# Squares of one unit's GELU rows on ACT, another place for the pair loads, and another spacing of the weight tiles

### Which function is being tuned?

```python
xn  = layernorm(x)
# attention: 16 heads of 64
q   = xn @ q_w.T + q_b
xd  = conv1d(xn, conv_w, stride=2, width=3) + conv_b
k, v = xd @ k_w.T + k_b, xd @ v_w.T + v_b
att = softmax(q @ k.T * scale) @ v @ out_w.T + out_b
# feed-forward: 1024 -> 4096 -> 1024
def ternary_linear(x, w):
    alpha = mean(abs(w))
    w_t   = sign(w) * (abs(w) > 0.5 * alpha)
    rms   = sqrt(sum(x * x)) / sqrt(d)
    return (x / (rms + 1e-8)) @ w_t.T
h   = gelu(ternary_linear(xn, w_up))
y   = x + att + ternary_linear(h, w_down)
```

### What does the change do?

Five things are edited. The weight sums inside the cycles stand 1.3 cycles apart and not 1.6, and the cycles that are kept free of tiles are 38 to 43 of each 64 and not 7 to 12. The load of the next pair is issued at cycle 33 of a pair and not at cycle 2. The multiply of the first unit's squares (31 blocks) is an ACT instruction, in a cycle before the addition, with two buffers `hsq`; the other units keep theirs on DVE. The first down projection may begin 7 cycles before the last conversion and not a cycle after it, and its first group waits for each converted tile by itself. The spreading matmuls `r1` come ahead of the two `thr` matmuls. `dg` and `bcf` share memory with `tb`.

```diff
-    if 7 <= _at % (CPB * NQT) < 13:
-        _at += 13 - _at % (CPB * NQT)
+    if 38 <= _at % (CPB * NQT) < 44:
+        _at += 44 - _at % (CPB * NQT)
     JOB_AT.append(int(_at))
-    _at += 1.6 if _j < NTERN + 8 else 1.2
+    _at += 2.0 if _j == NTERN - 1 else 1.3 if _j < NTERN + 8 else 1.2
...
-WORK = [("thr", 0, 0, 1), ("thr", 0, 1, 1), ("r1", 0, 0, NB)]
+WORK = [("r1", 0, 0, NB), ("thr", 0, 0, 1), ("thr", 0, 1, 1)]
...
             elif kind == "dn0" and u == 0:
-                ready = JOB_AT[-1] + 1
+                ready = JOB_AT[-1] - 7
...
-    dg = sb("dg", [128, QTS], BF16)
-    bcf = sb("bcf", [128, QTS], BF16)
+    dg, bcf = tb[:, 0:QTS], tb[:, QTS:2 * QTS]
...
-    hsq = sb("hsq", [128, QTS], F32)
+    hsq = [sb(f"hsq{i}", [128, QTS], F32) for i in range(2)]
...
-            if c % (CPB * NQT) == 2 and c // (CPB * NQT) + 1 < G:
+            if c % (CPB * NQT) == 33 and c // (CPB * NQT) + 1 < G:
                 pair(c // (CPB * NQT) + 1)
...
+        def square(fc):
+
+            if fc >= 3:
+                s.wait_ge(v_acc, fc - 1)
+            s.wait_ge(a_g, fc // BAT + 1)
+            s.activation(hsq[fc % 2][:, :], hT[:, fc * QTS:(fc + 1) * QTS], AF.Square).then_inc(a_sq, 1)
...
+            for fc in range(1, FG):
+                if c == SQUARES[0, fc] - 1:
+                    square(fc)
...
-                v.tensor_mul(hsq[:, :], h, h).then_inc(v_sq, 1)
-                v.wait_ge(v_sq, n - u)
-                v.tensor_add(hacc[:, :], hacc[:, :], hsq[:, :]).then_inc(v_acc, 1)
+                if u == 0:
+                    v.wait_ge(a_sq, fc)
+                else:
+                    v.tensor_mul(hsq[fc % 2][:, :], h, h).then_inc(v_sq, 1)
+                    v.wait_ge(v_sq, n - u - FG + 1)
+                v.tensor_add(hacc[:, :], hacc[:, :], hsq[fc % 2][:, :]).then_inc(v_acc, 1)
...
-                if u == 0:
-                    t.wait_ge(v_tern, NTERN)
...
+                        if u == 0 and i == 0:
+                            t.wait_ge(v_tern, 32 + fc + 1)
```

More of the change, by code:

```diff
@@ L290, in build_nc @@
     p_f, v_f = sem("p_f"), sem("v_f")
-    v_dg, d_xf, v_xf, a_g, v_sq, v_acc = (sem(n) for n in ("v_dg", "d_xf", "v_xf", "a_g", "v_sq", "v_acc"))
+    v_dg, d_xf, v_xf, a_g, a_sq, v_sq, v_acc = (
+        sem(n) for n in ("v_dg", "d_xf", "v_xf", "a_g", "a_sq", "v_sq", "v_acc"))
     a_l2, a_e2, v_rms, v_r2 = (sem(n) for n in ("a_l2", "a_e2", "v_rms", "v_r2"))
@@ L1170, in bank @@
                 return pF[r % 2]
[L1172 to L1176, removed]
             def spread_r1(u):
@@ L1188, in feed_forward @@
             yield from spread_r1(0)
+            for wi in range(2):
+                t.wait_ge(v_asum, wi + 1)
+                t.matmul(bank("thr", 0, wi)[:, 0:1], ones_sq[:, :], asum[:, NTERN + wi:NTERN + wi + 1],
+                         start=True, stop=True).then_inc(p_f, 1)
+                yield
             for u in range(NOWN):
```

### What did one profiled run look like?

The page is one execution under the profiler, slowest core; times in us unless marked ns, Lnnn a source line. Parts: engine busy times, 40 slices in busy tenths (PEclk is TensorE's granted clock), DMA queues, the critical chain, the costliest instruction groups (busy, mean ns, idle before and its releaser), DMA issues.

```text
span 1876.2 us, 27293 instructions; the slowest of 8 cores (1852.6 to 1876.2 us)
## 1 busy us (share of the span) xinstructions
PE 1716.3 (91%) x8252; PEld 655.8 (35%) x8252; DVE 993.7 (53%) x1390; ACT 1356.2 (72%) x1460; POOL 119.0 (6%) x132
## 2 busy tenths in 40 slices
PE   3799999978998878899999999999999999999999
PEld 1344445422222321233333333333333333333334
DVE  6674878645587889723125752126742126642333
ACT  3565776438987767877877888888888779878750
POOL 1010112100000000010010000010000100000000
PEclk9777899988999998899999999999999999999999
DMA  9974465897444434601200021101001200040027
GB/s 245 241 234 150 155 230 173 250 308 244 157 141 157 132 99 147 207 26 48 92 30 4 1 90 43 37 26 71 4 33 42 93 26 4 4 121 24 30 84 292
DMA packets 62433, 210.77 MB, mean 112 GB/s; under 512 B 6260, under 2 KB 22644, under 8 KB 58584
## 3 DMA queue, kind: packets, MB, share of 16 engines
q1 hardware_dynamic: 41592, 155.15, 26.1%
q0 software_dynamic: 14176, 41.29, 7.4%
q10 hardware_dynamic: 6528, 12.58, 1.8%
HBM read 167.72 MB, written 49.68 MB: 116 GB/s over the span
## 4 chain that ended last, share of the span: by engine, by line
PE 60%; DVE 13%; DMA 10%; issue 9%; ACT 5%; SPq 1%; DVEq 1%; ACTq 0%; POOL 0%; POOLq 0%
PE pw L1159 19%; PE pw L1147 12%; PE pw L1222 12%; PE pw L1197 7%; DMA xbuf<-wupT 3%; ACT ptw L695 3%; PE pw L1268 3%; DMA twb<-wdnT 3%; PE pw L1092 2%; PE pw L1080 2%; DVE hsq L964 2%; PE pw L1106 2%; DMA qwT_sb<-qwT 2%; DMA xbuf<-x_rot 2%; DVE tb L902 2%
## 5 line engine op out<-in xcount | busy, mean ns | idle before, releaser
L695 ACT ACTIVATE ptw<-pw 128x1024 bf16<-128x1024 f32 x1024 | 984.3, 1036 | 279.1 <-PE pw L1149 278.2
L1159 PE MATMUL pw<-ptw,kvw 128*128 128x512 bf16 x2048 | 561.3, 389 | 19.6 <-DVE rawb L913 14.5
L1147 PE MATMUL pw<-qg,kvw 64*128 64x512 bf16 x1024 | 360.8, 386 | 32.1 <-ACT ptw L695 20.3
L1149 PE MATMUL pw<-qg,kvw 64*128 64x512 bf16 x1024 | 366.9, 391 | 0.0
L1197 PE MATMUL pw<-xf,wup 128*128 128x512 bf16 x1024 | 254.0, 386 | 28.3 <-DVE stage L984 27.1
L1222 PE MATMUL pw<-wdn,hT 128*128 128x512 fp8e4 x1024 | 265.3, 381 | 8.8 <-DVE stage L984 5.6
L1159 PEld LDWEIGHTS pw<-ptw,kvw 128*128 128x128 bf16 x2048 | 151.5, 98 | 282.0 <-issue 186.3
L1147 PEld LDWEIGHTS pw<-qg,kvw 64*128 64x128 bf16 x1024 | 88.5, 93 | 367.3 <-issue 351.9
L984 DVE COPY stage<-pw 128x512 f32<-128x512 f32 x128 | 86.8, 687 | 129.8 <-PE pw L1197 129.0
L1197 PEld LDWEIGHTS pw<-xf,wup 128*128 128x128 fp8e4 x1024 | 100.1, 99 | 157.2 <-issue 43.8
L912 DVE COPY denb<-pw 64x512 f32<-64x512 f32 x32 | 22.2, 693 | 244.0 <-PE pw L1159 243.9
(11 more groups left out here) (90 smaller groups left out, 1333.2 us busy)
## 6 DMA issues: line engine op xcount, KB each, us to landing
xbuf<-x_rot SPq DMA_DIRECT2D x15, 2048.0 KB, 12.2
twb<-wdnT SPq DMA_DIRECT2D x60, 512.0 KB, 4.6
xbuf<-wupT SPq DMA_DIRECT2D x32, 512.0 KB, 11.1
twb<-wupT SPq DMA_DIRECT2D x32, 512.0 KB, 4.6
vp_sc<-vst POOLq DMA_DIRECT2D x16, 768.0 KB, 10.0
kvw<-vp_sc SPq DMA_DIRECT2D x7, 1536.0 KB, 12.0
kt_sc<-kst POOLq DMA_DIRECT2D x16, 512.0 KB, 7.6
twb<-x_rot SPq DMA_DIRECT2D x16, 512.0 KB, 3.7
```

Source lines behind the costliest of these rows:

```text
L695: s.activation(PTW[n % NPT][:, :], pW[n % 2][:, :], AF.Exp, bias=0.0, scale=SCALE).then_inc(a_e, 1)
L1147: t.matmul(pW[n % 2][:, 0:QTS], k_tile[0:64, kc * 128:(kc + 1) * 128], q_tile[0:64, col:col + QTS], start=True, stop=True)
L1149: t.matmul(pW[n % 2][:, 512:512 + QTS], k_tile[64:128, kc * 128:(kc + 1) * 128], q_tile[64:128, col:col + QTS], start=True, stop=True).the ...
L1159: ins = t.matmul(pAV[hd][:, 0:QTS], vg[(blk // NQT) % 2][:, c + hd * 64:c + hd * 64 + 128], PTW[n % NPT][:, hd * 512:hd * 512 + QTS], star ...
```

### What were the times without the change?

| | us |
|---|---|
| median of 3 runs | 1867.7 |
| lowest, highest | 1864.49, 1873.05 |
| the profiled execution, its own time | 1877.71 |
| its span (core 7, the slowest; granted clock 0.954) | 1876.2 |
| spans of the other cores | 1852.6 to 1866.7 |
| busy PE, ACT, DVE | 1716.3, 1356.2, 993.7 |

### What was predicted before the run?

It took PE as the limit from 1200 to 1400 us, and DVE or its waiters as costing time in the conversions before. Gains of 10 + 6 = 16 us, less a few for ACT's waits, gave 14 us: 1853 us, range 1837 to 1868.

### Did it help?

Run time went down by 0.77%.

| | before | after |
|---|---|---|
| median of all runs, us | 1868.12 (6 runs) | 1856.32 (6 runs) |
| profiled execution, its own time, us | 1877.71 | 1853.72 |
| its span, us | 1876.2 | 1852.2 |
| spans of all cores, us | 1852.6 to 1876.2 | 1847.1 to 1852.2 |
| busy PE, ACT, DVE, us | 1716.3, 1356.2, 993.7 | 1683.2, 1369.5, 973.2 |

The time is 0.9923 of before, with a 95% interval of 0.9894 to 0.9952: faster by some 14 us. The profiled execution of before was a long one, 10 us above its median, so the two spans differ by more than the kernels do; the ratio decides.

What follows compares the result with a forecast made beforehand.

Steps and rivals of the forecast that it cites:

- PE's idle time ahead of 800 us is DVE's doing: From 650 to 750 us, among the conversions, about 32 us are lost to DVE or what waits for it.
- half of the multiplies' 21 us is won, 10 us: Among the conversions, 31 multiplies (21 us) leave DVE's path for ACT; half is counted as gain, 10 us.
- some 23 cycles fewer without filler: Down projection may begin at cycle 119, not 142; PE idles 0.2 to 0.4 us per cycle without feed-forward matmuls: 5 to 8 us.
- few us for new waits of ACT: ACT's new waits on DVE's sums take a few us off the 16 us gain, leaving 14 us.
- The way to the other side: ACT holds exponentials back behind squares waiting for DVE's addition: 25 us on the path against 6 won, 1887 us; slower 0.10.

### Why was the prediction right, and where its terms were off?

The main cause of the measured gain is that the 31 multiplies of the squares left DVE, which paces the stretch of the conversions. With the change's order of the small matmuls and its shared buffers alone the kernel took 1.0031 of the time before; with the squares on ACT besides, and nothing else, it took 0.9950: 0.8%, 15 us. With the rest of the change present it was the same, 1.0003 with the squares on DVE and 0.9923 with them on ACT.

Point by point:

- That PE's idle time ahead of 800 us is DVE's doing: right as far as it was tested. In cycles 80 to 128, where most squares stand, with the same 578 matmuls, moving the squares took the stretch from 164.6 to 148.1 us (medians over the cores), while DVE's busy time fell from 141.9 to 125.5.
- That half of the multiplies' 21 us is won, 10 us: the mis-sized term. It measured 15 us. Left out altogether, neither on DVE nor on ACT, the multiplies give 1.0031 to 0.9926, or 19.6 us: nearly the whole of their time lay on the path. ACT gives back 4.5 us of that. Half was a guess where the rows had an answer: with DVE busy for 88 of 100 us, there was little idle time in which its work could have been free.
- That some 23 cycles fewer without filler (the feed-forward's matmuls, dealt out to the attention's cycles) give 6 us, from 0.2 to 0.4 us of idle PE in each (5 to 9 us; the prediction has 5 to 8): not shown, and the reason fails. New places and early down projection together are worth 0.27% and 0.28%, 5 us by the middles, in the two pairs of kernels that differ in just these (0.9950 to 0.9923 with the squares on ACT, 1.0031 to 1.0003 with them on DVE); but the intervals overlap in both pairs, so the gain isn't clear of noise. The places alone, which end the conversions 30 us sooner, gave nothing (0.9950 to 0.9949), and the early down projection alone, with the old places, cost 7 us (0.9950 to 0.9989). The step that failed is that a cycle without filler gives back its idle time when it goes: the idle time belonged to DVE's work, which stayed, and moved with it into the cycles with filler. With the new places PE's idle time in cycles 96 to 144 fell from 34 to 22 us on core 1, and in cycles 64 to 96 it rose from 12 to 20. Why the early start costs with the old places wasn't tried. The traces place 5 of the 7 us far behind the conversions: cycles 256 to 384, with the same 1662 matmuls, took 348.4 us without it and 353.7 with it (medians over the cores); the groups of all later units end at other cycles then.
- What the prediction left out: the order of the small matmuls and the shared buffers, which by themselves cost 0.31% (0.19 to 0.42%), 6 us. The traces place most of it in the first 32 cycles, which took 81.0 us before and 86.0 with these alone (means over the cores); the last section shows the wait. The memory that the buffers share with the conversions isn't written by one before cycle 51, so there it is the order.
- So the terms are +6, -15 and -5 us, of which the last isn't clear of noise. That they make 14 us together, as forecast, is in part luck: a gain that was taken 5 us too small and a cost of 6 us that was left out cancel. The prediction's few us for new waits of ACT are within the 15.
- The way to the other side, ACT holding exponentials back for 25 us: it exists, at 4.5 us. A square took 637 ns and not up to 805, DVE waited 8.8 us for squares, and no table load came with them: 64 before and after.

### What carries over to other kernels?

Where one engine paces a stretch, an instruction taken off it can be worth nearly its whole length, and the engine that takes it over charges what it hadn't free: here 19.6 of 21 us were won by the first, and 4.5 of 20 us charged by the second. The Trainium skill, "ScalarE: Activation LUTs", Rules for kernel authors, would have a multiply on VectorE and not on ScalarE, for the speed of single-source operations in bf16. This one has two tensors as its operands and an f32 result, and the trace has 684 ns for it on DVE and 637 on ACT; what decided was which engine had room.

Work put at shorter intervals isn't less work: ending the conversions 30 us sooner gained nothing by itself (0.9950 and 0.9949 of before). And a change of several parts is better priced part by part, since here the early down projection cost 7 us beside the old places and nothing beside the new ones (some 5 us faster by the middles of two intervals that overlap).

### What did the runs show of the hardware that was not expected?

Squares between exponentials and GELUs cost no table load: on core 7, 25 of the 31 stood behind an exponential and 6 right behind a GELU. The Trainium skill, "ScalarE: Activation LUTs", Table sets: the hidden batching unit, says that cheap functions appear in every set, without naming Square there; the 64 loads of this trace, as many as before, agree.

A wait that is only put elsewhere can grow. In the changed kernel PE stands for 21.6 us at the first small matmuls of the feed-forward, near the start of the cycles, since DVE is late with their operand. DVE stands before it at a weight sum and waits for the tile's DMA, 10.7 us on core 1 with the order and the shared buffers alone. PE's wait (core 7, group of this line, 380 to 800 us):

```profile
L1190 PE MATMUL pw<-tb,ones_bsq 128*128 128x128 bf16 x4 | 0.6, 300 | 21.6 <-DVE tb L953 21.6
```

Before the change these matmuls came later, and PE met the late DVE in two shorter waits, 10.1 us at the sums' matmul and 6.4 us at a block's copies on core 1:

```profile
PE pw L1174 <- DVE asum L817: 10.1, 1, 10.1
PE pw L1159 <- DVE rawb L913: 6.4, 1, 6.4
```

Cycles 0 to 32 on core 1 (time of the stretch, then the busy time of PE, its weight loads, DVE, ACT and GpSimd with their instructions, then granted clock, DMA share and GB/s); first before the change, then with the order of the small matmuls and the shared buffers alone:

```profile
381.98:463.34 81.36, 62.58 (x255) 15.87 (x256) 38.31 (x40) 59.29 (x66) 1.45 (x2) 0.83 0.81 248
382.47:467.80 85.33, 59.32 (x259) 16.30 (x260) 42.61 (x50) 59.13 (x66) 1.45 (x2) 0.86 0.74 235
```

Over the cores this is 77.7 to 83.3 us before, 84.2 to 87.9 with the order and the buffers alone, and 83.7 to 89.2 in the changed kernel. The exponentials of cycle 32 start at 471 us before and after the change all the same (medians over the cores, 470.9 and 471.0), because the front of the profiled execution of before ended later: its cycles began at 388 us and not at 384.

PE's clock fell in or right behind idle stretches. From 700 to 750 us of the kernel before the mean granted share was 0.83, where 1 is the full 2.4 GHz and the lower level is half of it: it fell to the lower level at 702, 716 and 730 us, beside idle stretches of PE of 3.9, 4.6 and 2.9 us. After the change the share there was 0.97. From 650 to 700 us it is the other way round, 0.97 before and 0.93 after, with 166 and 174 matmuls, so the number of matmuls in a stretch doesn't tell its clock. With the order and the buffers alone, cycles 80 to 128 took 160.4 us on core 1 at a share of 0.96 and 166.0 us on core 3 at 0.90, with the same 578 matmuls and 142 us of DVE's work in both. So a part of what a stall costs may be paid in matmuls at the lower clock; the runs don't tell how large a part of the 14 us that is.
